# A two-layer cross network on one core: a second split slot in PSUM, and layer 0's last chunk made for two tiles at once

## The chip, the cores and the metric

The kernel runs on one core of a Trainium2 chip. TensorE (PE) multiplies matrices, VectorE (DVE), ScalarE (ACT) and GpSimd (POOL) work elementwise, and SyncE (SP) issues DMA transfers; each runs its own queue of instructions in order and waits on semaphores. The metric is the device time of one execution in microseconds. PSUM is the memory that PE writes its sums to; it has eight banks of 128 x 512 f32, all of which this kernel uses. DVE and ACT read it too; here GpSimd works on SBUF alone.

## The reference

512 samples pick one row of 64 numbers from each of 32 tables. The rows x0 (32 x 64 a sample) go through two layers of the kind

```
def _cin_layer(h, x0, W, b):
    z = einsum('bhd,bmd->bhmd', h, x0).reshape(bsz, H * M, d)
    return relu(einsum('bcd,oc->bod', z, W) + b[None, :, None])
out0 = _cin_layer(inputs, inputs, W0, b0)      # 32 x 32 products, 128 outputs
next_hidden, direct0 = out0[:, :64], out0[:, 64:]
direct1 = _cin_layer(next_hidden, inputs, W1, b1)   # 64 x 32 products, 128 outputs
z = sum(concatenate([direct0, direct1], axis=1), axis=-1)
```

and three dense layers (208 to 512 to 256 to 1) follow on z and 16 dense features. All is f32.

## The kernel before

The samples are cut into 64 tiles of 8, so that a tile's columns are N = 8 x 64 = 512. A step i (`body`) does layer 0 of tile i and layer 1 of tile t = i - 2 (LAG = 2); four steps are written out ahead of a loop unrolled by four. Nothing but the text sets the order of each engine's queue; where engines hand over to each other there are counting semaphores (`mult0_done` for DVE's products of layer 0, `prod0_done` for PE's reading of them, and so on).

A tile's rows are gathered by POOL (`emb`), stored by SP to `x_dram` twice over, and loaded again in the arrangements that the products need: `x4` (the common factor of layer 0), `s0` (the other factors, five rows of 512 a partition), `s1` (those of layer 1, eight slots). ACT copies x4 to the PSUM bank f0 (`fixed0`), and the hidden rows of layer 0, which go through `hid` and two DMA copies into `hid4`, to the two banks f1 (`fixed1`). DVE multiplies s0 by f0 and s1 by f1, so each of its products has one operand in PSUM and one in SBUF.

**Layer 0** uses the symmetry of its products and so has four full chunk halves and one half-used one. The four (`z0`, two DVE instructions of 128 x 1024) go to PE as exact f32 (`pairs0`, L576). The last chunk (`s0[:, buf, 4]`, weights `w04`) is split: DVE makes the product into the PSUM bank zv[:, 0] (`zv4`, L515), ACT rounds it to fp32r into `z04` (L414), DVE subtracts the two in the lower 64 partitions (`low0`, L522), and PE does a single matmul (`rest0`, L582).

**Layer 1** has eight slots of two halves. GROUPS gives their kinds. An *exact* slot is multiplied by PE in f32 (`exact1`, L593). A split slot is rounded by ACT to fp32r (`high`, L396 and L398), and the rest z - z_hi is made by POOL (kind *pool*, product in SBUF, L320) or by DVE (kind *vec*, product in the two PSUM banks zv, L478); PE then does three fp32r matmuls for each half, hi x hi, hi x w_lo and lo x hi (`split1`, L615). ACT also makes hid (`hidden`, L373) and the sums over each sample's 64 columns, eight instructions of 64 columns a tile for each layer (`sums0` L377, `sums1` L384).

Before, slots 0 and 1 are exact, 2, 3, 5, 6 and 7 pool, and 4 is vec. zv serves both slot 4 and the last chunk of layer 0 and is free for one when the other has been subtracted. PE's order in a step is pairs0, exact1, rest0, split1. PE cannot begin pairs0 of a tile until ACT has made hid and the sums of the tile before, as they read the same bank out0.

## Time and profile before

| | us |
|---|---|
| median of 3 executions | 1057.65 |
| lowest, highest | 1057.3, 1058.84 |
| the profiled execution | 1058.84 |
| its span in the profile | 1056.7 |

| engine | busy us in the span | share |
|---|---|---|
| PE, matmuls | 1022.6 | 97% |
| DVE | 909.5 | 86% |
| POOL | 890.1 | 84% |
| ACT | 861.0 | 81% |

An engine's busy time in a step can be set beside the time between two steps of PE. Durations in the profile overlap a little where one instruction starts while the one before still drains, so the distance from start to start is what a queue pays; a busy sum counts overlaps once.

### The profile page before, as it was taken

What the parts mean: (1) busy time and instruction counts of PE and PEld (TensorE: products, weight loads), DVE (VectorE), ACT (ScalarE), POOL (GpSimd) and SP (SyncE); (2) the same over time, 40 slices, a digit from 0 to 9 for tenths busy, and PEclk for the clock granted to TensorE, in tenths of its full rate; (3) what the DMA queues carried; (4) which work ended last, traced back from release to release, by engine and by line L of the source; (5) the groups of instructions that cost most, each with busy time, mean ns of one, the idle gap of its engine ahead of it and who ended that gap; (6) DMA issues with size and microseconds to landing.
All of it is one profiled execution on the core that took longest, in us unless ns stands there. A gap on an engine that the chain in (4) does not pass through costs nothing.

```text
span 1056.7 us, 15886 instructions
## 1 busy us (share of the span) xinstructions
PE 1022.6 (97%) x3453; PEld 652.1 (62%) x3453; DVE 909.5 (86%) x750; ACT 861.0 (81%) x2578; POOL 890.1 (84%) x514
## 2 busy tenths in 40 slices
PE   3699999999999999999999999999999999999998
PEld 2266666666666666666666666666666666666673
DVE  4689989999999999999999989999999998999760
ACT  2578888898898888889889888888988888898872
POOL 5289999888988988988898898889889889887871
PEclk9699999999999999999999999999999999999999
DMA  7899988888898888888889899888888888988420
GB/s 218 295 379 302 285 280 283 301 264 280 300 269 279 294 291 272 281 307 270 270 297 281 273 288 306 258 280 307 268 279 288 292 268 284 309 263 273 160 57 0
DMA packets 98640, 283.91 MB, mean 269 GB/s; under 512 B 13425, under 2 KB 30577, under 8 KB 82114
## 3 DMA queue, kind: packets, MB, share of 16 engines
q1 hardware_dynamic: 93298, 279.39, 81.8%
q0 software_dynamic: 4096, 4.20, 1.2%
q10 hardware_dynamic: 1232, 0.17, 0.1%
q8 instruction: 5, 0.08, 0.0%
q14 instruction: 9, 0.07, 0.0%
HBM read 241.77 MB, written 8.39 MB: 237 GB/s over the span
## 4 chain that ended last, share of the span: by engine, by line
PE 92%; POOL 2%; DMA 2%; ACT 2%; issue 1%; DVE 1%; POOLq 0%; SPq 0%; ACTq 0%
PE out L615 49%; PE out L576 21%; PE out L593 20%; POOL z_lo L320 2%; PE out L582 1%; PE f L637 1%; DMA s<-x_dram 1%; ACT z_hi L396 1%; DMA emb<-in_tables,idx 1%; POOL emb L300 0%; DMA x_dram<-emb 0%; ACT junk L384 0%; DVE z L495 0%; DVE z1x L495 0%; DMA idx<-in_ids 0%
## 5 line engine op out<-in xcount | busy, mean ns | idle before, releaser
L320 POOL TENSOR_TENSOR z_lo<-z,z_hi 128x1024 fp32r<-128x1024 f32 x320 | 757.5, 2397 | 100.4 <-ACT z_hi L396 99.4
L495 DVE TENSOR_TENSOR z<-s,f 128x2048 f32<-128x2048 f32 (+1 forms) x192 | 370.0, 1927 | 1.9
L396 ACT ACTIVATE z_hi<-z 128x2048 fp32r<-128x2048 f32 (+1 forms) x192 | 315.1, 1641 | 42.8 <-DVE z L495 40.5
L615 PE MATMUL out<-z_hi,w_hi 128*128 128x512 f32 x768 | 305.7, 398 | 2.2 <-POOL z_lo L320 2.1
L615 PE MATMUL out<-z_lo,w_hi 128*128 128x512 f32 x768 | 304.0, 396 | 0.0
L615 PE MATMUL out<-z_hi,w_lo 128*128 128x512 f32 x768 | 303.5, 395 | 0.0
L576 PE MATMUL out<-z,w0x 128*128 128x512 f32 x512 | 235.6, 604 | 13.1 <-ACT junk L377 8.2
L593 PE MATMUL out<-z1x,w1x 128*128 128x512 f32 x512 | 230.2, 592 | 0.0
L507 DVE TENSOR_TENSOR z<-s,f 128x1024 f32<-128x1024 f32 x128 | 155.5, 1221 | 61.0 <-PE out L576 51.1
L495 DVE TENSOR_TENSOR z1x<-s,f 128x1024 f32<-128x1024 f32 x128 | 155.1, 1221 | 43.0 <-ACT f L367 33.5
L615 PEld LDWEIGHTS out<-z_hi,w_hi 128*128 128x128 f32 x768 | 144.5, 188 | 51.6 <-issue 15.3
L593 PEld LDWEIGHTS out<-z1x,w1x 128*128 128x128 f32 x512 | 97.3, 190 | 121.7 <-issue 121.0
L576 PEld LDWEIGHTS out<-z,w0x 128*128 128x128 f32 x512 | 98.9, 194 | 114.5 <-issue 108.9
L615 PEld LDWEIGHTS out<-z_hi,w_lo 128*128 128x128 f32 x768 | 144.4, 188 | 35.3 <-issue 0.7
L615 PEld LDWEIGHTS out<-z_lo,w_hi 128*128 128x128 f32 x768 | 144.3, 188 | 35.0
L384 ACT ACTIVATE junk<-out,b_sb 128x64 f32<-128x64 f32 x512 | 151.7, 321 | 9.1 <-PE out L615 9.1
L377 ACT ACTIVATE junk<-out,b_sb 64x64 f32<-64x64 f32 x512 | 151.1, 308 | 1.6
L300 POOL DMA_INDIRECT emb<-in_tables,idx_now x120 | 115.9, 966 | 27.4 <-issue 21.6
L373 ACT ACTIVATE hid<-out,b_sb 64x512 f32<-64x512 f32 x64 | 43.9, 686 | 99.3 <-PE out L582 99.1
L384 ACT ACTIVATION_READ_ACCUMULATOR junk<-out,b_sb (+1 forms) x512 | 110.0, 215 | 0.0
L377 ACT ACTIVATION_READ_ACCUMULATOR junk<-out,b_sb (+1 forms) x512 | 101.3, 198 | 0.0
L495 DVE TENSOR_TENSOR zv<-s,f 128x1024 f32<-128x1024 f32 x64 | 78.6, 1229 | 2.1
(66 smaller groups left out, 513.9 us busy)
## 6 DMA issues: line engine op xcount, KB each, us to landing
s<-x_dram SPq DMA_DIRECT2D x128, 1024.0 KB, 7.7
s<-x_dram SPq DMA_DIRECT2D x128, 512.0 KB, 5.3
hid<-hid SPq DMA_DIRECT2D x128, 256.0 KB, 4.4
x<-x_dram SPq DMA_DIRECT2D x64, 256.0 KB, 4.0
s<-x_dram SPq DMA_DIRECT2D x64, 256.0 KB, 5.9
x_dram<-emb SPq DMA_DIRECT2D x63, 128.0 KB, 4.1
emb<-in_tables,idx_now POOLq DMA_INDIRECT x120, 5.4
z<-in_L_rec_W SPq DMA_DIRECT2D x1, 1024.0 KB, 5.6
```

What stands on the lines that cost most here:

```text
L300: pool.indirect_dma_start(emb[:, buf, j, :], None, table, bass.IndirectOffsetOnAxis(ap=indices.bitcast(U32), axis=0),).then_inc(gathered[b ...
L320: nc.gpsimd.tensor_tensor(z1_lo[:, s, :, :], z1[:, k, :, :], z1_hi[:, s, :, :].bitcast(F32), ALU.subtract).then_inc(lo_pool_done, 1)
L373: nc.scalar.activation(hid[:, :], out0[0:H, :], ACT.Relu, bias=b0_sb[0:H, :]).then_inc(hid_done, 1)
L377: done = nc.scalar.activation(junk[H:P, 0, r, :], out0[H:P, r * D:(r + 1) * D], ACT.Relu, bias=b0_sb[H:P, :], accum_out=zA[H:P, bass.ds(t ...
L384: done = nc.scalar.activation(junk[:, 1, r, :], out1[:, model % 2, r * D:(r + 1) * D], ACT.Relu, bias=b1_sb[:, :], accum_out=zB[:, bass.ds ...
L396: nc.scalar.activation(z1_hi[:, a:a + n, :, :], z1[:, k:k + n, :, :], ACT.Copy).then_inc(hi_pool_done, 1)
L495: nc.vector.tensor_tensor(dst, s1[:, mt % 2, j:j + n, :].unsqueeze(2).broadcast_to([P, n, 2, N]), f1[:, :, :].unsqueeze(1).broadcast_to([P ...
L507: nc.vector.tensor_tensor(z0[:, k, :, :], s0[:, buf, 2 * k:2 * k + 2, :], f0[:, :].unsqueeze(1).broadcast_to([P, 2, N]), ALU.mult).then_in ...
L576: last = nc.tensor.matmul(out0[:, :], w0x[:, 2 * k + h, :], z0[:, k, h, :], start=(k == 0 and h == 0), stop=False)
L582: nc.tensor.matmul(out0[:, :], w04[:, :], z04[:, :], start=False, stop=True).then_inc(prod0_done, 1)
L593: last = nc.tensor.matmul(out1[:, model % 2, :], w1x[:, j, h, :], z1x[:, j, h, :], start=(j == 0 and h == 0), stop=False)
L615: last = nc.tensor.matmul(out1[:, model % 2, :], w[:, s, h, :], z[:, s, h, :], start=False, stop=(j == C1 - 1 and h == 1 and n == 2))
```

## The change

Six things change.

1. Slot 1 is split instead of exact, and there are two vec slots: slot 0 exact, 1, 2, 4, 5 and 7 pool, 3 and 6 vec. Both vec slots use zv one after the other; the second one's subtraction stands in the next step's queue of DVE.
2. The last chunk of layer 0 is made once for two tiles, in the first step of each pair: 64 of its 128 rows belong to one tile and 64 to the other. Its common factor x4p and its other factor z4p are both loaded anew (`load_pair`, eight transfers of 32 partitions). ACT copies x4p to f0 after the four chunks of that tile have read f0 (`fixed4`), DVE multiplies z4p by it in place in SBUF (`mult4`), ACT rounds it into z04, DVE subtracts (`low0`, both operands now in SBUF), and each tile's matmul uses one of two versions of w04, whose rows for the other tile are zero.
3. zv no longer holds anything of layer 0.
4. ACT's order in a step is another: the sums of layer 1 stand between the roundings instead of ahead of them, and those of layer 0 right behind hid.
5. SP's first instructions are in another order; the second tile's store is SP's instead of ACT's; W1 is loaded ahead of the tiles.
6. DVE makes w1_lo before the first tile's products.

```
-GROUPS = [("exact", [0]), ("exact", [1]), ("pool", [2, 3]), ("vec", [4]), ("pool", [5, 6]), ("pool", [7])]
+GROUPS = [("exact", [0]), ("pool", [1, 2]), ("vec", [3]), ("pool", [4, 5]), ("vec", [6]), ("pool", [7])]
...
-        s0 = sb("s0", [P, 2, 5, N])
+        s0 = sb("s0", [P, 2, 4, N])
+        x4p = sb("x4p", [P, N])
+        z4p = sb("z4p", [P, N])
...
+            def load_pair(t, model):
+                base = base_of(t)
+                kept, used = [now(landed(t + a, model + a, UNROLL, STORES)) for a in range(2)], now(t)
+                for a in range(2):
+                    sp.wait_ge(stored[(model + a) % UNROLL], kept[a])
+                if model >= 2:
+                    sp.wait_ge(lo0_done, used)
+                for part in range(2):
+                    for a in range(2):
+                        p = part * H + a * R
+                        for dst, row in ((x4p, 0), (z4p, F // 2)):
+                            src = bass.AP(x_dram, base + (a * FF + row) * N, [[N, F // 2], [0, 2], [1, N]])
+                            sp.dma_start(dst[p:p + R, :], src).then_inc(pair_in, 16)
...
             store(0, 0)
-            sp.dma_start(w1, W1).then_inc(w1_in, 16)
+            store(1, 1)
             load0(0, 0)
+            load_pair(0, 0)
+            store(2, 2)
+            store(3, 3)
+            load0(1, 1)
...
                 if 0 <= model - 1 < TILES:
                     copies(i - 1, model - 1)
+                if model % 2 == 1 and model + 1 < TILES:
+                    load_pair(i + 1, model + 1)
...
-            act.wait_ge(gathered[1], GATHERS)
-            act.dma_start(bass.AP(x_dram, FF * N, ...
...
+            def fixed4(t):
+                act.wait_ge(pair_in, 64 * (t + 2))
+                act.wait_ge(mult0_done, 2 * t + 2)
+                nc.scalar.activation(f0[:, :], x4p[:, :], ACT.Copy).then_inc(f4_done, 2)
...
                 t, mt = i - LAG, model - LAG
-                if mt >= 2:
-                    sums1(t - 2, mt - 2)
                 if mt >= 1:
+                    high(t - 1, mt - 1, 4)
                     high(t - 1, mt - 1, 5)
                 if mt >= 0:
                     fixed1(t, mt)
+                if model < TILES and model % 2 == 0:
+                    fixed4(i)
                 if 1 <= model <= TILES:
                     hidden(i - 1, model - 1)
-                if model < TILES:
-                    act.wait_ge(mult0_done, 3 * i + 3)
+                    sums0(i - 1)
+                if model < TILES and model % 2 == 0:
+                    act.wait_ge(mult4_done, i + 2)
                     if model > 0:
                         act.wait_ge(prod0_done, 3 * i)
-                    nc.scalar.activation(z04[:, :], zv4, ACT.Copy).then_inc(hi0_done, 1)
-                if 1 <= model <= TILES:
-                    sums0(i - 1)
+                    nc.scalar.activation(z04[:, :], z4p[:, :], ACT.Copy).then_inc(hi0_done, 2)
                 if model + 1 < TILES:
                     fixed0(i + 1, model + 1)
                 if mt >= 0:
-                    for g in range(NE, GN - 1):
-                        high(t, mt, g)
+                    high(t, mt, 1)
+                    high(t, mt, 2)
+                if mt >= 2:
+                    sums1(t - 2, mt - 2)
+                if mt >= 0:
+                    high(t, mt, 3)
...
+                if mt >= 1:
+                    low(t - 1, 1)
+                def mult4():
+                    dve.wait_ge(f4_done, i + 2)
+                    nc.vector.tensor_tensor(z4p[:, :], z4p[:, :], f0[:, :], ALU.mult).then_inc(mult4_done, 2)
                 def low0():
-                    if model < TILES:
-                        dve.wait_ge(hi0_done, i + 1)
-                        nc.vector.tensor_tensor(z04[H:P, :], zv4[H:P, :], z04[H:P, :].bitcast(F32), ALU.subtract).then_inc(lo0_done, 1)
+                    dve.wait_ge(hi0_done, i + 2)
+                    nc.vector.tensor_tensor(z04[H:P, :], z4p[H:P, :], z04[H:P, :].bitcast(F32), ALU.subtract).then_inc(lo0_done, 2)
...
-                for g in range(3):
-                    mult1(t, mt, g)
-                low0()
+                mult1(t, mt, 0)
+                if first_of_pair:
+                    mult4()
+                mult1(t, mt, 1)
+                if first_of_pair:
+                    low0()
+                if mt > 0:
+                    dve.wait_ge(lo_vec_done, NV * t)
+                mult1(t, mt, 2)
...
                 mult1(t, mt, 3)
+                low(t, 0)
+                dve.wait_ge(lo_vec_done, NV * t + 1)
                 mult1(t, mt, 4)
-                low(t)
                 mult1(t, mt, 5)
```

How the queues stand, at three places. First PE, in the first step that does both layers (`out<-z,w0x` is pairs0, `z1x` exact1, `out<-z,w` rest0, `z_hi` and `z_lo` split1). Before:

```order
L576 MATMUL out<-z,w0x 128x512 x4
L593 MATMUL out<-z1x,w1x 128x512 x4
L582 MATMUL out<-z,w 128x512
L615 MATMUL out<-z_hi,w_hi 128x512
L615 MATMUL out<-z_hi,w_lo 128x512
```

and now:

```order
L615 MATMUL out<-z,w0x 128x512 x4
L632 MATMUL out<-z1x,w1x 128x512 x2
L621 MATMUL out<-z,w 128x512
L654 MATMUL out<-z_hi,w_hi 128x512
L654 MATMUL out<-z_hi,w_lo 128x512
```

Two of the four exact matmuls of layer 1 are gone, and the split matmuls behind them are 42 instead of 36.

Second DVE, in the third step (tile 2 of layer 0, tile 0 of layer 1), the first of a pair. Before:

```order
L507 TENSOR_TENSOR z0<-s0,f0 128x1024 x2
L515 TENSOR_TENSOR zv<-s0,f0 128x512
L495 TENSOR_TENSOR z1x<-s1,f1 128x1024 x2
L495 TENSOR_TENSOR z1<-s1,f1 128x2048
L522 TENSOR_TENSOR z04<-zv,z04 64x512
L495 TENSOR_TENSOR zv<-s1,f1 128x1024
L495 TENSOR_TENSOR z1<-s1,f1 128x2048
L478 TENSOR_TENSOR z1_lo<-zv,z1_hi 128x1024
L495 TENSOR_TENSOR z1<-s1,f1 128x1024
```

and now, with the semaphores that each waits for:

```order
L531 TENSOR_TENSOR z1x<-s1,f1 128x1024 [waits s1_in00,f1_done]
L551 TENSOR_TENSOR z4p<-z4p,f0 128x512 [waits f4_done]
L531 TENSOR_TENSOR z1<-s1,f1 128x2048
L554 TENSOR_TENSOR z04<-z4p,z04 64x512 [waits hi0_done]
L531 TENSOR_TENSOR zv<-s1,f1 128x1024
L531 TENSOR_TENSOR z1<-s1,f1 128x2048 [waits s1_in01]
L514 TENSOR_TENSOR z1_lo<-zv,z1_hi 128x1024 [waits hi_vec_done]
L531 TENSOR_TENSOR zv<-s1,f1 128x1024 [waits lo_vec_done]
L531 TENSOR_TENSOR z1<-s1,f1 128x1024
```

The last chunk's product has moved from behind z0 to behind slot 0, its subtraction reads z4p and z04, and zv is written twice in the step.

Third ACT, in the same step. Before (z is z04, the sums of layer 1 are not there yet):

```order
L367 ACTIVATE f<-hid 128x1024
L373 ACTIVATE hid<-out,b_sb 64x512
L414 ACTIVATE z<-zv 128x512
L377 ACTIVATE junk,zA<-out,b_sb 64x64 x8
L349 ACTIVATE f<-x 128x512
L396 ACTIVATE z_hi<-z 128x2048
```

and now:

```order
L398 ACTIVATE f<-hid 128x1024
L380 ACTIVATE f<-x4p 128x512
L404 ACTIVATE hid<-out,b_sb 64x512
L408 ACTIVATE junk,zA<-out,b_sb 64x64 x8
L447 ACTIVATE z<-z4p 128x512
L374 ACTIVATE f<-x 128x512
```

The copy of the shared factor stands ahead of hid, and z04's rounding stands behind the sums.

## Rows read from the trace of the kernel before

**Rows 1.** The page, part 1: busy us, share of span, instructions.

```profile
PE 1022.6 (97%) x3453; PEld 652.1 (62%) x3453; DVE 909.5 (86%) x750; ACT 861.0 (81%) x2578; POOL 890.1 (84%) x514
```

**Rows 2.** One stretch: busy us of each engine, clock, DMA share, GB/s.

```profile
core 0: us, PE busy (x) PEld busy (x) DVE busy (x) ACT busy (x) POOL busy (x), PEclk, DMA share, GB/s
500.00:515.50 15.50, 15.50 (x54) 10.00 (x53) 14.16 (x12) 13.31 (x42) 13.90 (x9) 1.00 0.87 272
```

**Rows 3.** Timeline of PE, 992 to 1057 us: start, length, what.

```profile
994.67 3.60 PE L576 MATMUL out<-z,w0x 128*128 128x512 f32 x8
998.11 3.60 PE L593 MATMUL out<-z1x,w1x 128*128 128x512 f32 x8
...
1001.78 0.40 PE L615 MATMUL out<-z_hi,w_hi 128*128 128x512 f32 x1
...
1010.18 3.60 PE L593 MATMUL out<-z1x,w1x 128*128 128x512 f32 x8
...
1037.39 0.40 PE L615 MATMUL out<-z_lo,w_hi 128*128 128x512 f32 x1
```

**Rows 4.** Groups of instructions, 200 to 860 us: busy, mean ns of one.

```profile
L320 POOL TENSOR_TENSOR z_lo<-z,z_hi 128x1024 fp32r<-128x1024 f32 x213 | 504.5, 2396 | 49.6 <-ACT z_hi L396 48.9
...
L478 DVE TENSOR_TENSOR z_lo<-zv,z_hi 128x1024 fp32r<-128x1024 f32 x43 | 52.4, 1218 | 0.0
...
L398 ACT ACTIVATE z_hi<-zv 128x1024 fp32r<-128x1024 f32 x43 | 44.3, 1030 | 1.0
...
L522 DVE TENSOR_TENSOR z<-zv,z 64x512 fp32r<-64x512 f32 x43 | 29.9, 695 | 1.4
L515 DVE TENSOR_TENSOR zv<-s,f 128x512 f32<-128x512 f32 x43 | 29.6, 689 | 0.0
```

**Rows 5.** Timeline of all engines, 500 to 534 us: start, length, what, idle before.

```profile
505.76 0.69 ACT L373 ACTIVATE hid<-out,b_sb 64x512 f32<-64x512 f32 x1 [1.76 <-PE out L582]
...
506.67 2.28 DVE L495 TENSOR_TENSOR z<-s,f 128x2048 f32<-128x2048 f32 x1
...
508.98 0.69 DVE L522 TENSOR_TENSOR z<-zv,z 64x512 fp32r<-64x512 f32 x1
...
509.71 1.23 DVE L495 TENSOR_TENSOR zv<-s,f 128x1024 f32<-128x1024 f32 x1
...
512.05 4.73 POOL L320 TENSOR_TENSOR z_lo<-z,z_hi 128x1024 fp32r<-128x1024 f32 x2 [1.13 <-ACT z_hi L396]
...
513.97 3.60 PE L576 MATMUL out<-z,w0x 128*128 128x512 f32 x8
...
517.60 1.22 DVE L507 TENSOR_TENSOR z<-s,f 128x1024 f32<-128x1024 f32 x1 [0.50 <-PE out L576]
...
518.74 0.69 DVE L515 TENSOR_TENSOR zv<-s,f 128x512 f32<-128x512 f32 x1
```

**Rows 6.** Waits, 200 to 860 us: who for whom, us, times, longest.

```profile
DVE z L507 <- PE out L576: 36.2, 84, 0.5
...
DVE z1x L495 <- ACT f L367: 10.7, 42, 0.7
...
DVE z1x L495 <- PE out L593: 5.3, 30, 0.2
```

**Rows 7.** Waits of SP's queue, 200 to 860 us.

```profile
SPq L248 <- ACT hid L373: 239.5, 42, 5.8
```

**Rows 8.** Timeline of PE, 0 to 100 us.

```profile
31.58 6.63 PE L576 MATMUL out<-z,w0x 128*128 128x512 f32 x8 [8.21 <-ACT junk L377]
...
62.91 3.60 PE L576 MATMUL out<-z,w0x 128*128 128x512 f32 x8
...
79.79 3.60 PE L576 MATMUL out<-z,w0x 128*128 128x512 f32 x8
```

**Rows 9.** Timeline of all engines, 7 to 32 us.

```profile
13.55 0.40 ACTq L342 DMA_DIRECT2D x_dram<-emb  x1
...
16.57 2.35 DVE L507 TENSOR_TENSOR z<-s,f 128x1024 f32<-128x1024 f32 x2 [7.33 <-ACT f L349]
```

**Rows 10.** The page, part 6: DMA issues, KB each, us to landing.

```profile
s<-x_dram SPq DMA_DIRECT2D x64, 256.0 KB, 5.9
```

More of the change, by code:

```diff
@@ L28 @@
 FIRST = LAG + 2
-GROUPS = [("exact", [0]), ("exact", [1]), ("pool", [2, 3]), ("vec", [4]), ("pool", [5, 6]), ("pool", [7])]
+GROUPS = [("exact", [0]), ("pool", [1, 2]), ("vec", [3]), ("pool", [4, 5]), ("vec", [6]), ("pool", [7])]
 GN = len(GROUPS)
 POOL_SLOTS = [j for kind, slots in GROUPS if kind == "pool" for j in slots]
-VEC = [slots[0] for kind, slots in GROUPS if kind == "vec"][0]
+VEC_SLOTS = [j for kind, slots in GROUPS if kind == "vec" for j in slots]
 POOL_GROUPS = [n for n in range(GN) if GROUPS[n][0] == "pool"]
@@ L265, in body @@
                     load0(2, 2)
-                    load1(0, 0, (1,))
-                    store(3, 3)
+                    load_pair(2, 2)
+                    load1(0, 0)
+                    return
+                if model == 2:
+                    copies(1, 1)
+                    load0(3, 3)
+                    load1(1, 1)
+                    store(4, 4)
                     return
@@ L500, in body @@
                 buf = model % 2
+                first_of_pair = model < TILES and model % 2 == 0
                 if model < TILES:
@@ L551, in _ @@
             pe.wait_ge(w0s_done, 2)
-            nc.tensor.transpose(f1[:, 1, 0:P], w04_flat, ident[:, :]).then_inc(transposed, 1)
-            pe.wait_ge(w1_in, 16)
+            for a in range(2):
+                last = nc.tensor.transpose(f1[:, 1, a * P:(a + 1) * P], w04_flat[:, a * P:(a + 1) * P], ident[:, :])
+            last.then_inc(transposed, 1)
             for n in range(C1 // 2):
@@ L580, in rest0 @@
             def rest0(i, model):
-                pe.wait_ge(lo0_done, i + 1)
-                nc.tensor.matmul(out0[:, :], w04[:, :], z04[:, :], start=False, stop=True).then_inc(prod0_done, 1)
+                pe.wait_ge(lo0_done, i + 2 - model % 2)
+                nc.tensor.matmul(out0[:, :], w04[:, model % 2, :], z04[:, :], start=False, stop=True).then_inc(prod0_done, 1)
             def exact1(t, model):
```

102 lines of the change are left out of this document (45 added, 57 removed).

## The prediction

> **What bounds the kernel now.** First the page's busy times: PE 97% of the span, the others 81 to 86% [rows 1]. Then one steady stretch, to see whether the missing 3% are there: PE is busy in all of the 15.50 us, DVE for 14.16, ACT 13.31, POOL 13.90, at a granted clock of 1.00 [rows 2]. So the 3% lie in the first and last tiles, and the period of a tile is the length of one PE step. Third, PE's rows near the end give that step's parts [rows 3]: layer 0's four exact chunk halves 994.67 to 998.11, 3.44 us; layer 1's two exact slots 3.43 and the one matmul of layer 0's last chunk 0.24 (998.11 to 1001.78, 3.67 together); then 36 split matmuls to 1010.18, 8.40, or 0.233 each. Sum 15.51. Steps that start at 79.79 and 994.67 [rows 8, 3] lie 914.9 us apart, 59 steps of 15.506: every one of them is that length, so nothing but PE sets it. Last the waits: those of the other engines (DVE for PE's reading of z0, POOL and ACT for each other) are spare time of 1.2 to 1.8 us a tile, not causes [rows 5, 6].
>
> **PE, per tile.** One slot leaves the exact form and joins the split one. An exact slot is half of 3.43, 1.72 us. A split slot is six matmuls, 6 x 0.233 = 1.40. The last chunk stays one matmul a tile. New step: 3.44 + 1.72 + 0.24 + 42 x 0.233 = 15.19, 0.315 less. Over 59 steps that is 18.6 us, if PE stays fed.
>
> **DVE, per tile.** Added: a second subtraction from zv, 1.218 us [rows 4]. Its eight products of layer 1 stay eight, in the same number of wide and narrow instructions. Removed: half of the last chunk's product and half of its subtraction, since both now serve two tiles, (0.689 + 0.695)/2 = 0.69 [rows 4]. Now DVE is occupied for 15.51 less its waits, 36.2 + 10.7 + 5.3 us over the 42.6 tiles of 200 to 860 us [rows 6], 1.23 a tile: 14.28. After: 14.28 + 1.22 - 0.69 = 14.81 of 15.19; in a pair, 15.5 in the first tile and 14.1 in the second, 29.6 of 30.38. The first runs 0.3 over, the second gives it back. The margin falls from 1.23 to 0.38 a tile and is the thin place of this forecast. The new product reads f0 in PSUM and z4p in SBUF like its neighbours; I take the old 0.69 for it and for the subtraction, whose operands are now both in SBUF. That form has no row; its nearest row, with zv in PSUM, took 0.695 [rows 4], and POOL's own with both operands in SBUF took 2.40 for 1024 elements against DVE's 1.22 with one in PSUM [rows 4]. If the form cost DVE that same ratio it would be 1.4 us; it could also be as short as 0.35, so 0.35 to 1.4 bounds it, or 0.35 less to 0.7 more a pair, and the upper end alone would use most of the margin.
>
> **ACT, per tile.** Added one rounding copy of zv, 1.03 [rows 4]; half a copy into f0 in, half a z04 copy of the same size out, near zero. 13.31 + 1.03 = 14.34 of 15.19. The sums move behind two roundings. **POOL** has the same five subtractions and two gathers: 13.90 and about 0.6 between gathers, 14.5 of 15.19.
>
> **Do the hand-offs fit?** An engine below its period can still stall another, so I lay out the first tile of a pair by the new order, T being the start of PE's step. DVE's second z0 product starts at T + 3.63 now (517.60 less 513.97) [rows 5] and will again, for PE's first part is unchanged. Start to start a narrow DVE instruction takes 1.14 (517.60 to 518.74), a wide one 2.3 (506.67 to 508.98), the half ones 0.73 (508.98 to 509.71) [rows 5]. Then: subtraction of the last tile's second zv slot at T + 4.8, slot 0 at 5.9, the shared product at 7.1, slots 1 and 2 at 7.8, the shared subtraction at 10.1, slot 3 at 10.8, slots 4 and 5 at 12.0, subtraction of slot 3 at 14.3, slots 6 and 7 at 15.5 and 16.7. ACT: f0 with the shared factor at T + 4.9; hid at 5.6, since the last chunk's matmul ends 1.72 earlier than now (7.3 by the row at 505.76); sums to 8.6; z04 to 9.2; next f0 to 9.8; rounding of slots 1 and 2 from 10.1 to 12.0, of slot 3 to 13.0, sums to 15.3, of 4 and 5 to 17.2. Each is in time: the shared factor at 5.5 for DVE at 7.1; z04 at 9.2 for 10.1; slot 3's rounding at 13.0 for 14.3. POOL takes 4.73 for slots 1 and 2 [rows 5] from 12.0, gathers, then three more at the same rate for 4, 5 and 7, done at about T + 26.3; PE wants slot 7 at T + 15.19 + 5.39 + 8.40 = 29.0. 2.7 us are left. So PE stays the bound.
>
> **SP.** Per pair, two s0 issues go and eight of x4p and z4p come, 6 more at 0.54 to 0.65 each, 3.9 us, ahead of the store and the loads of the next tile. They fall where SP waits now for hid, 239.5 us over 42 tiles, 5.7 each [rows 7]. First issue at about T + 7.7, last at T + 12.5; even with the 5.9 us that the load of s0's fifth row takes to land [rows 10] they are there at 18.4, and ACT wants them at T + 15.19 + 4.9 = 20.1, DVE not before 22.3. The bytes are those of before.
>
> **First and last steps.** Before, the second tile's PE step starts at 31.58 (after 8.21 us of waiting for ACT's sums, and layer 0 takes twice its usual time, 6.63), the fourth's at 62.91 and the fifth's at 79.79 [rows 8]. In the new order ACT is no longer held until 13.55 by its own store [rows 9], but SP is, so tile 0's first load goes out later; DVE makes the low weights, seven small subtractions, ahead of z0, whose start I put at 19 to 21 in place of 16.57 [rows 9]. The second tile needs no z04, so ACT's sums come sooner and its PE step at an estimated 27 to 29 rather than 31.58. Then the eight pieces of the second pair stand ahead of s1's first load, and push it by some 4 us. The two cancel within what I can tell; I leave the step at 62.91 where it is, and give it 3 us either way. The step from 62.91 lasted 16.88, 1.37 more than the steady 15.51, POOL's subtractions being late by that; POOL now gets slot 1 as its first work instead of slot 2, so I count 15.19: 1.7 us gained. At the end, three steps without cover differ: each of the last three PE steps, from 994.67 on, is 0.32 shorter, 1.0 together; they ran from 994.67 to 1037.6, 42.9 us, where their parts (15.51, 11.84, and 11.84 with 3.4 of the dense layer inside) sum to 42.6, so a wait of some 0.3 stays or goes. I count 1.2. The dense layers behind 1037.39 [rows 3] are untouched.
>
> **The sum.** 18.6 + 1.7 + 1.2 = 21.5 us. Span 1056.7 - 21.5 = 1035.2; with the 2.1 us around it, 1037.3 for the profiled execution of 1058.84; that one lies 1.2 above the median of 1057.65, so **1036**. With 3 us for the start and 2 for the end: 1031 to 1041.
>
> **Rival 1, the slower side: the shared subtraction waits for POOL.** Both of its operands are in SBUF, and so are both of POOL's in each of its five subtractions; no steady DVE instruction of before had that, each had one operand in PSUM, so no row shows whether the two get in each other's way. If DVE had to sit out a whole POOL subtraction, 2.40 us, once a pair, the pair would take 29.6 + 2.4 = 32.0, 16.0 a tile: 59 x 0.49 = 29 us more, less 3 from start and end, about **1084**. It decides from 1.4 us of waiting (31.02 less 29.6). Against it: by the layout the subtraction comes at T + 10.1, and POOL's last one of the step before ends at T + 10.4 to 11.1, after which POOL sits idle until about 12.0, as it does now for 1.13 [rows 5]; so the wait is 0.3 to 1.0, inside the margin of 0.8. Waiting moves DVE into that gap, not into the next POOL run.
> The rule behind this rival is the Trainium skill's, SBUF — State Buffer, section "Who interferes with whom": a DVE instruction with two SBUF inputs contends with a GpSimd instruction that reads SBUF, and the later of the two is blocked for the whole of the other. By that rule alone the result would be 1084 at worst phase and 1036 at the phase laid out above.
>
> **Rival 2, DVE as the bound.** Hand-offs or waits of this kind cost 0.8 to 1.4 a pair. At 1.2 the pair takes 30.8, 15.4 a tile, and 0.11 x 59 = 6.5 plus 2.9 are left of the gain: about **1048**. For it: the margin is 0.8 of 30.4. Against: DVE runs some 10 us ahead of PE's need, so only the mean counts.
>
> **Rival 3, the pieces land late.** Eight pieces of 32 partitions have no row. If they went one behind the other at over 1.9 us each, the last would come later than T + 23, the shared product would hold DVE's queue in front of slots 1 to 7 for over 1.4 us, and the pair would pass 31.02. At 2.2 us each DVE would lose 3.6 a pair: 33.2, 16.6 a tile, 59 x 1.1 less 3 is 62 us more, **1120**. The nearest row speaks against it: a load of four times a piece's bytes takes 5.9 us from issue to landing, with others in flight beside it [rows 10].
>
> **Chances.** Forecast, PE bound: 0.68. A better start than 1031: 0.04. Rival 2, 1041 to 1055: 0.14. Within 0.2% (2.1 us, about what a measurement of this kernel can tell from no change): 0.04. Rival 1 in full: 0.07; rival 3: 0.03. So faster 0.86, same 0.04, slower 0.10. 1030 to 1048 holds the first two and half of rival 2, 0.79.
>
> **What the new profile would show.** Right: a step of PE of 15.19, busy in all of it, DVE at 14.7 to 14.8, no wait of PE for POOL or DVE between the fourth and the 64th tile. Rival 1: the shared subtraction long, or a gap before it, 2 us and more. Rival 2: PE idle before a split matmul or before z0's in each second step. Rival 3: ACT idle before the shared factor. Wrong start: the fourth tile's step not at 60 to 66 us.

## The result and the profile after

| | us |
|---|---|
| changed kernel, median of 18 executions | 1055.11 |
| lowest, highest | 1052.68, 1057.88 |
| kernel before, beside it, median of 18 | 1058.34 |
| ratio, 95% interval | 0.9970, 0.9963 to 0.9977 |
| the profiled execution, its span | 1056.61, 1054.8 |

The kernel is faster, but by 3 us where 21.5 were forecast, and 1055 lies outside the range of 1030 to 1048. First the busy times of the changed kernel, the page's part 1:

```profile
PE 1013.3 (96%) x3582; PEld 672.3 (64%) x3582; DVE 977.3 (93%) x755; ACT 905.4 (86%) x2642; POOL 904.5 (86%) x514
```

PE has 9 us less to do than in [rows 1] and still 96% of the span. DVE has gone from 909.5 to 977.3. A long steady stretch and one of two tiles, busy times of each engine, as in [rows 2]:

```profile
200.00:860.00 660.00, 659.90 (x2362) 440.89 (x2360) 654.38 (x472) 599.41 (x1762) 607.91 (x343) 1.00 0.85 287
500.00:530.90 30.90, 30.89 (x112) 20.68 (x111) 30.69 (x23) 28.10 (x83) 28.34 (x16) 1.00 0.84 284
```

PE still looks full, but that reading deceives: a split matmul has a row of 0.40 us [rows 3] where the next one can start 0.233 on, so gaps under 0.17 us stay hidden, and DVE is busy for 99% of the stretch. What is wrong stands in the groups of 200 to 860 us, busy time and mean ns of one, that answer to [rows 4]:

```profile
L346 POOL TENSOR_TENSOR z_lo<-z,z_hi 128x1024 fp32r<-128x1024 f32 x215 | 509.9, 2401 | 32.7 <-ACT z_hi L427 28.1 <-POOL idx_now L339 3.9
...
L514 DVE TENSOR_TENSOR z_lo<-zv,z_hi 128x1024 fp32r<-128x1024 f32 x86 | 104.8, 1218 | 0.0
...
L554 DVE TENSOR_TENSOR z<-z4p,z 64x512 fp32r<-64x512 f32 x22 | 57.0, 2590 | 2.6 <-ACT z L447 1.9
...
L551 DVE TENSOR_TENSOR z4p<-z4p,f 128x512 f32<-128x512 f32 x22 | 15.0, 680 | 0.0
```

The zv subtraction costs 1.218 us and the shared product 0.680, as forecast. The shared subtraction (L554) takes 2.59 us where the old one took 0.695. What it does in these 2.59 us is in the timeline of DVE and POOL around one pair's first step (start, length, what, idle before), followed to the next pair:

```profile
507.64 7.16 POOL L346 TENSOR_TENSOR z_lo<-z,z_hi 128x1024 fp32r<-128x1024 f32 x3
...
510.41 2.28 DVE L531 TENSOR_TENSOR z<-s,f 128x2048 f32<-128x2048 f32 x1
...
512.76 2.60 DVE L554 TENSOR_TENSOR z<-z4p,z 64x512 fp32r<-64x512 f32 x1
514.73 0.67 POOL L339 COPY idx_now<-idx 128x2 int32 x1
515.39 1.23 DVE L531 TENSOR_TENSOR zv<-s,f 128x1024 f32<-128x1024 f32 x1
...
526.90 2.28 DVE L531 TENSOR_TENSOR z<-s,f 128x2048 f32<-128x2048 f32 x1
...
529.30 1.92 ACT L427 ACTIVATE z_hi<-z 128x2048 fp32r<-128x2048 f32 x1 [0.93 <-DVE z L531]
...
529.78 0.19 POOL L339 COPY idx_now<-idx 128x2 int32 x1
...
531.30 2.38 POOL L346 TENSOR_TENSOR z_lo<-z,z_hi 128x1024 fp32r<-128x1024 f32 x1 [1.33 <-ACT z_hi L427]
...
543.53 2.58 DVE L554 TENSOR_TENSOR z<-z4p,z 64x512 fp32r<-64x512 f32 x1 [0.17 <-ACT z L447]
545.46 0.69 POOL L339 COPY idx_now<-idx 128x2 int32 x1
546.14 1.23 DVE L531 TENSOR_TENSOR zv<-s,f 128x1024 f32<-128x1024 f32 x1
```

Three things are to be seen. L554 starts at 512.76 while POOL is in its run of three subtractions, and ends at 515.36, 0.63 us after POOL has gone on to its next instruction (514.73): it has waited for the end of POOL's instruction and then done its own work. POOL's copy of two index columns, which starts behind that run, takes 0.67 us beside L554 and 0.19 at 529.78, where nothing of the kind runs on DVE. And the next L554 stands in the same place 30.77 us later, though PE needs 30.38 for a pair. The rule that the prediction named for its first rival, the Trainium skill's, SBUF — State Buffer, section "Who interferes with whom", says that of a DVE instruction with two SBUF inputs and a GpSimd instruction that reads SBUF one is blocked until the other is done. By these rows the trace agrees, in both directions.

The start is off too. PE's first part of each step (timeline of PE, 0 to 104 us), with ACT's rows behind it, against [rows 8]:

```profile
31.34 5.37 PE L615 MATMUL out<-z,w0x 128*128 128x512 f32 x8 [3.30 <-ACT junk L408]
...
47.34 6.00 PE L615 MATMUL out<-z,w0x 128*128 128x512 f32 x8 [10.40 <-ACT junk L408]
...
69.46 3.60 PE L615 MATMUL out<-z,w0x 128*128 128x512 f32 x8
...
89.55 1.98 PE L632 MATMUL out<-z1x,w1x 128*128 128x512 f32 x4 [1.31 <-ACT junk L415]
...
97.97 0.50 PE L654 MATMUL out<-z_hi,w_hi 128*128 128x512 f32 x1 [0.60 <-POOL z_lo L346]
```

```profile
43.47 0.60 ACT L380 ACTIVATE f<-x4p 128x512 f32<-128x512 f32 x1 [7.29 <-DMA z4p<-x_dram]
44.09 0.68 ACT L404 ACTIVATE hid<-out,b_sb 64x512 f32<-64x512 f32 x1
```

The fourth step starts at 69.46, where the prediction left it at 62.91 and said 60 to 66. ACT's copy of the shared factor waits 7.29 us for the pieces of the second pair; hid and the sums stand behind it in ACT's queue, and PE waits 10.40 us for the sums. Part of this varies from one execution to the next: in the profiles of e1, e4, e5, e10 and e11 below, whose first two steps are ordered as here, the third step starts at 44.84 to 46.13 and the fourth at 66.93 to 68.10, so this execution had the latest start of the six.

At the end, too, PE has a new wait for ACT's sums, those of layer 1, in the last step (timeline of PE, 992 to 1056 us):

```profile
1020.68 1.98 PE L632 MATMUL out<-z1x,w1x 128*128 128x512 f32 x4 [0.82 <-ACT junk L415]
```

**Where the 19.6 us are** that the span of 1054.8 has over the forecast 1035.2: 6.6 in the fourth step's start; 2.4 in the step from 84.65 to 102.27, which took 17.62 and has PE's waits of 1.31 and 0.60 above; 9.7 in the 58 steps from 102.27 to 992.99, which took 890.72, or 15.357 each instead of 15.19; 0.9 behind them. The step between, 69.46 to 84.65, took 15.19.

### The profile page after: what moved, and what is told of

The parts are those of the page before. It is cut to its first block, busy times and chain, and to the rows that moved or that the text cites. A ratio compares the mean times of both kernels' runs of the same rounds, so it can differ in the third digit from the quotient of the medians.

```text
span 1054.8 us, 16824 instructions
## 1 busy us (share of the span) xinstructions
PE 1013.3 (96%) x3582; PEld 672.3 (64%) x3582; DVE 977.3 (93%) x755; ACT 905.4 (86%) x2642; POOL 904.5 (86%) x514
## 4 chain that ended last, share of the span: by engine, by line
PE 84%; DVE 4%; POOL 3%; issue 2%; DMA 2%; ACT 2%; SPq 2%; POOLq 0%; ACTq 0%; DVEq 0%
PE out L654 53%; PE out L615 18%; PE out L632 9%; POOL z_lo L346 3%; DVE z L531 2%; PE out L621 1%; DMA z4p<-x_dram 1%; SPq L250 1%; DVE z_lo L514 1%; DVE zv L531 1%; PE f L676 1%; POOL emb L326 1%; DMA emb<-in_tables,idx 0%; DVE z1x L531 0%; ACT junk L415 0%
## 5 line engine op out<-in xcount | busy, mean ns | idle before, releaser
L654 PE MATMUL out<-z_hi,w_hi 128*128 128x512 f32 x896 | 358.7, 400 | 4.2 <-POOL z_lo L346 4.1
L654 PE MATMUL out<-z_lo,w_hi 128*128 128x512 f32 x896 | 354.3, 395 | 0.0
L654 PE MATMUL out<-z_hi,w_lo 128*128 128x512 f32 x896 | 354.1, 395 | 0.0
L654 PEld LDWEIGHTS out<-z_lo,w_hi 128*128 128x128 f32 x896 | 168.4, 188 | 40.7
L654 PEld LDWEIGHTS out<-z_hi,w_lo 128*128 128x128 f32 x896 | 168.5, 188 | 40.0 <-issue 0.7
L429 ACT ACTIVATE z_hi<-zv 128x1024 fp32r<-128x1024 f32 x128 | 134.1, 1048 | 50.9 <-DVE zv L531 50.1
L544 DVE TENSOR_TENSOR z<-s,f 128x1024 f32<-128x1024 f32 x128 | 150.4, 1215 | 11.4 <-DMA s<-x_dram 10.9
L531 DVE TENSOR_TENSOR zv<-s,f 128x1024 f32<-128x1024 f32 x128 | 157.1, 1228 | 3.2
L514 DVE TENSOR_TENSOR z_lo<-zv,z_hi 128x1024 fp32r<-128x1024 f32 x128 | 155.9, 1218 | 3.8 <-ACT z_hi L429 3.6
L632 PE MATMUL out<-z1x,w1x 128*128 128x512 f32 x256 | 123.0, 603 | 2.1 <-ACT junk L415 2.1
L632 PEld LDWEIGHTS out<-z1x,w1x 128*128 128x128 f32 x256 | 46.3, 189 | 68.7 <-issue 60.4
```

The costliest lines, as they stand in the source:

```text
L429: nc.scalar.activation(z1_hi[:, a, :, :], zv[:, :, :], ACT.Copy).then_inc(hi_vec_done, 1)
L514: nc.vector.tensor_tensor(z1_lo[:, a, :, :], zv[:, :, :], z1_hi[:, a, :, :].bitcast(F32), ALU.subtract).then_inc(lo_vec_done, 1)
L531: nc.vector.tensor_tensor(dst, s1[:, mt % 2, j:j + n, :].unsqueeze(2).broadcast_to([P, n, 2, N]), f1[:, :, :].unsqueeze(1).broadcast_to([P ...
L544: nc.vector.tensor_tensor(z0[:, k, :, :], s0[:, buf, 2 * k:2 * k + 2, :], f0[:, :].unsqueeze(1).broadcast_to([P, 2, N]), ALU.mult).then_in ...
L632: last = nc.tensor.matmul(out1[:, model % 2, :], w1x[:, j, h, :], z1x[:, j, h, :], start=(j == 0 and h == 0), stop=False)
L654: last = nc.tensor.matmul(out1[:, model % 2, :], w[:, s, h, :], z[:, s, h, :], start=False, stop=(j == C1 - 1 and h == 1 and n == 2))
```

## The experiments

Each was timed beside the kernel before, whose medians were 1057.25 to 1058.54.

### What makes the subtraction long

**e1: one operand in PSUM.**

```
-nc.vector.tensor_tensor(z04[H:P, :], z4p[H:P, :], z04[H:P, :].bitcast(F32), ALU.subtract)
+nc.vector.tensor_tensor(z04[H:P, :], f1[H:P, 0, :], z04[H:P, :].bitcast(F32), ALU.subtract)
```

> The changed kernel with one operand replaced: the shared subtraction reads the 64 x 512 block of f1, in PSUM, in the place of z4p in SBUF. The values of layer 0's last chunk are therefore wrong; size, place in the queue and waits are those of the changed kernel. Theory A (two SBUF operands make DVE sit out GpSimd's running subtraction): the instruction falls from a mean of 2.59 us to 0.69, a pair on DVE from 30.77 to 28.9, PE becomes the bound and its step goes from a mean of 15.36 to 15.19; about 58 x 0.17 = 10 us less, some 1045 us. Rival B (whatever DVE does at that place waits 1.9 us, for instance for z04 from ScalarE or for a slow write of fp32r): the instruction stays at 2.59 us and the time at 1055.

1045.63 us, ratio 0.9879 (0.9862 to 0.9896), span 1044.0. Group of 200 to 860 us, and its place behind the start of PE's step and beside POOL's copy:

```profile
L554 DVE TENSOR_TENSOR z<-f,z 64x512 fp32r<-64x512 f32 x22 | 15.3, 695 | 0.7
```

```profile
498.08 3.60 PE L615 MATMUL out<-z,w0x 128*128 128x512 f32 x8
...
508.03 0.69 DVE L554 TENSOR_TENSOR z<-f,z 64x512 fp32r<-64x512 f32 x1
508.56 0.17 POOL L339 COPY idx_now<-idx 128x2 int32 x1
```

It runs beside POOL's last subtraction, which ends at 508.56, without waiting for it: 0.695 in the mean of 22. PE's steps are 15.19 and PE is busy for all 660 us. One operand of one half-size instruction is worth 9.5 us of 1055.

**e2: the same, computing the right values.** The product goes into f0's bank instead of z4p, and the rounding and the subtraction read it there; ACT's next f0 has to wait for the subtraction (`lo0_done` for `mult4_done`) and moves behind the rounding of slots 1 and 2.

```
-nc.vector.tensor_tensor(z4p[:, :], z4p[:, :], f0[:, :], ALU.mult).then_inc(mult4_done, 2)
+nc.vector.tensor_tensor(f0[:, :], z4p[:, :], f0[:, :], ALU.mult).then_inc(mult4_done, 2)
...
-nc.vector.tensor_tensor(z04[H:P, :], z4p[H:P, :], z04[H:P, :].bitcast(F32), ALU.subtract).then_inc(lo0_done, 2)
+nc.vector.tensor_tensor(z04[H:P, :], f0[H:P, :], z04[H:P, :].bitcast(F32), ALU.subtract).then_inc(lo0_done, 2)
```

> The changed kernel with the shared product written in place into f0, in PSUM, instead of into z4p: ScalarE rounds it from f0 and DVE subtracts f0 and z04, so that one operand is in PSUM. The next common factor can be copied to f0 only after the subtraction, so on ScalarE it is moved behind the rounding of slots 1 and 2. Theory A: the subtraction takes 0.69 us, PE steps are 15.19 us, 1045 us as with the operand exchanged. Rival C (f0, now held longer, becomes the new wait): DVE's first z0 product of each second step waits for f0 by 0.3 us or more and PE's mean step stays at 15.3 or above, 1050 us or more.

1044.61, ratio 0.9880 (0.9864 to 0.9897); the subtraction takes 0.695 and PE's steps are 15.19, so f0, now held longer, does not hold up PE. What e1 gained was not a gain from reading other data.

**e3: the form put into the kernel before.** Both operands of the last chunk's subtraction (L522) are in SBUF, once a tile. The kernel leaves the last chunk's remainder out, so its values are wrong.

```
-nc.vector.tensor_tensor(z04[H:P, :], zv4[H:P, :], z04[H:P, :].bitcast(F32), ALU.subtract)
+nc.vector.tensor_tensor(z04[H:P, :], wtA[H:P, :], z04[H:P, :].bitcast(F32), ALU.subtract)
```

> The kernel before with one operand replaced: its subtraction of layer 0's last chunk, once a tile, reads 64 x 512 zeros in SBUF (wtA) in the place of zv in PSUM, so the last chunk's remainder is wrong. By the trace of before the subtraction begins 0.55 us after the start of GpSimd's third subtraction of a row of three (508.98 against 508.4), which ends at 510.8. Theory A: it takes 1.8 + 0.6 = 2.4 us in place of 0.695; DVE's 14.28 us a tile become 16.0, above PE's 15.51, and the kernel is slower by up to 60 x 0.5 = 30 us, 1088 us; if its phase moves out of GpSimd's way, less. Rival B: 0.695 us and no change of the time.

1072.42, ratio 1.0135 (1.0118 to 1.0152):

```profile
L522 DVE TENSOR_TENSOR z<-wtA,z 64x512 fp32r<-64x512 f32 x42 | 49.1, 1168 | 1.3
```

0.695 has become 1.17 in the mean, and the kernel loses 15 us; 2.4 and up to 1088 us had been expected. So the instruction needs no shared chunk to be slow. How long it takes depends on when in POOL's run it comes: one by one the rows of 200 to 860 us go from 0.69 to 1.66, and each that comes during it ends about 0.6 us after POOL has gone on. In all 64 tiles it is 0.47 x 64 = 30 us longer, and the kernel about half of that.

**e4: the same instruction in POOL's pause.** Only the place in DVE's queue changes: behind slot 3's product.

```
-                if first_of_pair:
-                    low0()
                 if mt > 0:
                     dve.wait_ge(lo_vec_done, NV * t)
                 mult1(t, mt, 2)
+                if first_of_pair:
+                    low0()
```

> The changed kernel with the shared subtraction one place later in DVE's queue, behind slot 3's product instead of ahead of it; nothing else. In the changed kernel it reaches the head of the queue at 512.76 and GpSimd's subtraction ends at 514.73; 1.14 us later it would wait 0.8 instead of 1.9. Theory A (the wait lasts to the end of GpSimd's current instruction): it takes about 1.5 us, or 0.69 once PE is the bound and it falls into GpSimd's pause; a pair on DVE is below 29.7, PE's step 15.19, about 1045 us. Rival B (a fixed price of this form of instruction while GpSimd works): it stays at 2.59 and the time at 1055. Rival D: it meets the next row of GpSimd's subtractions, as long as now or longer, same time or slower.

1044.22, ratio 0.9870 (0.9854 to 0.9886), span 1042.8. Timeline of DVE and POOL:

```profile
504.33 0.17 POOL L339 COPY idx_now<-idx 128x2 int32 x1
504.90 0.69 DVE L554 TENSOR_TENSOR z<-z4p,z 64x512 fp32r<-64x512 f32 x1
...
505.85 2.42 POOL L346 TENSOR_TENSOR z_lo<-z,z_hi 128x1024 fp32r<-128x1024 f32 x1 [1.35 <-ACT z_hi L427]
```

It comes 0.40 us behind POOL's copy, is done in 0.69, and POOL's next run starts 0.26 later. Both operands are in SBUF and it costs nothing. e1, e2 and e4 agree within 1.4 us and lie 9.5 to 10.9 below the changed kernel. The 58 steps that took 890.72 us there, from the sixth on, take 880.83 in e4 (98.96 to 979.79), so the wait is behind all of the 9.7 us of the steady part; what else is missing is in the first and last steps.

### Why the wait is 1.9 and not 0.3 to 1.0

In e1, where nothing waits, T (the start of PE's step) is 498.08; the subtraction comes at T + 9.95 and POOL's last one ends at T + 10.5. The prediction had 10.1 and 10.4 to 11.1. So at the pace of PE the wait should be as small as it said, inside the margin. Two explanations were open: that a bad start had put the pipeline into a slow course that then keeps itself, or that the wait grows from any beginning.

**e5: a late PE.** Eight exact matmuls that change nothing, some 6.9 us, ahead of PE's fourth step, so that the other engines are far ahead and PE alone sets the pace.

```
+                    if model == 3 and k == 0:
+                        for _ in range(8):
+                            nc.tensor.matmul(out0[:, :], w0x[:, 0, :], z0[:, 0, 0, :], start=True, stop=True)
```

> The changed kernel with eight useless exact matmuls (some 6.9 us of TensorE) at the start of its fourth step, nothing else; the sum is begun anew behind them, so the output stays that of the reference. In the run with the operand exchanged the shared subtraction stands at T + 9.95 and GpSimd's last subtraction ends at T + 10.5, so under theory A it would wait 0.6 there; in the changed kernel it waits 1.9, because DVE itself sets the pace. Theory A1 (the long wait keeps itself up: a DVE that is late for one step meets GpSimd 1.9 us before its end in every second step, and one that TensorE holds back does not): with TensorE late at the start, the subtraction is 1.0 to 1.3 us in the steady part, the steps are 15.19, and 3 to 4.5 us net at the start are paid for by some 9 later: about 1050, faster than the changed kernel in spite of more work. Rival E (the wait is 1.9 wherever DVE starts, and only DVE's own sum counts): mean step 15.36, the same 1055 or, if the stall adds, up to 1060.

1057.79, ratio 0.9987 (0.9976 to 0.9998), where about 1050 had been expected. PE's steps are 15.19 from 74.97 on until 211.64, and meanwhile, in the timeline of DVE:

```profile
84.91 0.69 DVE L554 TENSOR_TENSOR z<-z4p,z 64x512 fp32r<-64x512 f32 x1
...
115.28 1.18 DVE L554 TENSOR_TENSOR z<-z4p,z 64x512 fp32r<-64x512 f32 x1
...
145.66 1.58 DVE L554 TENSOR_TENSOR z<-z4p,z 64x512 fp32r<-64x512 f32 x1
...
176.03 2.00 DVE L554 TENSOR_TENSOR z<-z4p,z 64x512 fp32r<-64x512 f32 x1
...
206.40 2.40 DVE L554 TENSOR_TENSOR z<-z4p,z 64x512 fp32r<-64x512 f32 x1
...
236.97 2.64 DVE L554 TENSOR_TENSOR z<-z4p,z 64x512 fp32r<-64x512 f32 x1 [0.18 <-ACT z L447]
```

The starts lie 30.37 apart, PE's beat, but each takes 0.4 us longer than the one before. So the long wait is not a bad start that keeps itself up: the first wait is 0.49, inside the 0.3 to 1.0 that the prediction said, and it grows by itself until it is that of the changed kernel. Where the 0.4 comes from stands between two of these, all engines:

```profile
115.83 0.68 POOL L339 COPY idx_now<-idx 128x2 int32 x1
116.49 1.23 DVE L531 TENSOR_TENSOR zv<-s,f 128x1024 f32<-128x1024 f32 x1
...
130.40 1.92 ACT L427 ACTIVATE z_hi<-z 128x2048 fp32r<-128x2048 f32 x1 [0.51 <-DVE z L531]
...
132.40 2.42 POOL L346 TENSOR_TENSOR z_lo<-z,z_hi 128x1024 fp32r<-128x1024 f32 x1 [0.64 <-ACT z_hi L427]
...
146.63 0.65 POOL L339 COPY idx_now<-idx 128x2 int32 x1
147.27 1.23 DVE L531 TENSOR_TENSOR zv<-s,f 128x1024 f32<-128x1024 f32 x1
```

This is a loop. From the instruction behind the shared subtraction (116.49) DVE works without a pause until the product of slots 1 and 2 of the next tile: ACT starts on it at 130.40, 13.91 later. ACT's rounding takes 2.00 to POOL's start. POOL's five subtractions and two gathers end at 146.63, 14.23 on. The next shared subtraction ends just behind them, and DVE goes on at 147.27, 0.64 later. Together 30.78. In the changed kernel, at 515.39, 529.30, 531.30, 545.46 and 546.14 of its timeline above, the four parts are 13.91, 2.00, 14.16 and 0.68: 30.75, with a wait of 1.9 instead of 0.5. The loop does not contain the wait, and PE is not in it. It takes 0.4 more than PE's 30.37, so it falls behind by 0.4 a pair until it sets the pace.

**e8: a longer PE step.** One useless matmul of 128 columns, first in each PE step.

```
+                    if k == 0:
+                        nc.tensor.matmul(out0[:, 0:P], w0x[:, 0, :], z0[:, 0, 0, 0:P], start=True, stop=True)
```

> The changed kernel with one useless exact matmul of 128 columns more in each step of TensorE (some 0.2 us, begun anew behind it, so the output stays); nothing else. The run with the stall showed the wait of the shared subtraction growing by 0.4 us from pair to pair (1.18, then 1.58 us for the instruction) although TensorE set the pace at first: what DVE is late in a pair's first step delays GpSimd's last subtraction of the next, which delays DVE again. Theory H (a feedback with gain one: the wait grows while a pair leaves DVE less time than it needs, 0.4 us too little): with 0.4 us more a pair the growth stops, the instruction stays at 1.0 to 1.6 us in the steady part, and the step is 15.4. Rival I (the wait ends at 1.9 in any case): 2.59 us in the steady part, step 15.4. Either way about 1058 us.

One execution, 1058.6. PE's step is 15.41, 30.82 a pair, 0.05 above the loop. L554 in the timeline of DVE:

```profile
236.25 2.62 DVE L554 TENSOR_TENSOR z<-z4p,z 64x512 fp32r<-64x512 f32 x1 [0.17 <-ACT z L447]
...
575.17 2.37 DVE L554 TENSOR_TENSOR z<-z4p,z 64x512 fp32r<-64x512 f32 x1
...
760.13 2.07 DVE L554 TENSOR_TENSOR z<-z4p,z 64x512 fp32r<-64x512 f32 x1
...
945.16 1.70 DVE L554 TENSOR_TENSOR z<-z4p,z 64x512 fp32r<-64x512 f32 x1
```

From 144 to 390 us it stays at 2.6 and the subtractions come 30.79 apart in the mean, about the loop's pace. From there on they come 30.83 apart, PE's pace, and it shrinks, by 0.30 in the six pairs from 575 to 760: 0.05 a pair, the difference of 30.82 and 30.77. The wait neither settled at the 1.0 to 1.6 expected nor stayed.

**e10 and e11: the loop made shorter and longer, with the same instructions.** In both the shared subtraction stays where the change put it. e10, in the second step of each pair only:

```
-                if mt >= 1:
+                if mt >= 1 and first_of_pair:
                     low(t - 1, 1)
...
                 mult1(t, mt, 1)
                 if first_of_pair:
                     low0()
+                if mt >= 1 and not first_of_pair:
+                    low(t - 1, 1)
```

> The changed kernel, the shared subtraction at its own place with both operands in SBUF; in the second step of each pair alone, DVE makes the second zv slot's subtraction behind the product of slots 1 and 2 instead of ahead of slot 0. DVE has the same instructions. A later look at the two traces (changed kernel, and the one with extra matmuls at the start) suggests a loop: from the end of the shared subtraction DVE needs 13.9 us to the product of slots 1 and 2 of the odd step, ACT 2.0 to round it, POOL 14.2 for its five subtractions and two gathers, and the next shared subtraction ends 0.6 behind POOL: 30.77 us, whether the wait was 0.5 or 1.9. Loop theory: the moved subtraction takes 1.13 out of it, 29.6 is less than the 30.38 that PE needs for a pair, so PE sets the pace again: PE busy all 660 us between 200 and 860, shared subtraction under 1.5 us and not growing, about 1045 us. Rival, DVE's own sum as the bound (its instructions and the wait for POOL add up to 30.77 whatever the order): nothing changes, 2.6 us and 1055.

1045.60, ratio 0.9896 (0.9874 to 0.9917), span 1040.9. Window and group of 200 to 860 us:

```profile
200.00:860.00 660.00, 660.00 (x2393) 450.68 (x2392) 639.93 (x479) 617.24 (x1783) 617.38 (x349) 1.00 0.84 289
```

```profile
L554 DVE TENSOR_TENSOR z<-z4p,z 64x512 fp32r<-64x512 f32 x22 | 26.5, 1207 | 0.7
```

PE sets the pace again. The subtraction still waits, 0.5 us, and this costs nothing that can be told from e4: the state that the prediction described. It is reached from a long wait: one by one the instruction takes 2.47 us at 109.67, 1.51 at 230.43 and 1.13 to 1.21 from 260 to 860. Between 140 and 231 us the subtractions come 29.89 to 30.06 apart, so the loop is shorter than PE's 30.38; one as short as the expected 29.6 was not seen. e11 makes slot 3's product ahead of slots 1 and 2 in the same steps:

```
-                mult1(t, mt, 1)
+                if model % 2 == 0:
+                    mult1(t, mt, 1)
...
                 mult1(t, mt, 2)
+                if model % 2 == 1:
+                    mult1(t, mt, 1)
```

with ACT's rounding of slots 1 and 2 waiting for both.

> The changed kernel, with one swap in the second step of each pair alone: DVE makes slot 3's product (1.14 us start to start) ahead of slots 1 and 2 instead of behind them; ACT's order stays. No engine gets more work. Loop theory: the swap puts 1.14 us into the loop of 30.77, which becomes 31.9 a pair, 15.95 a tile; 29 pairs by 1.14 are 33 us, so about 1088; should ACT's or POOL's spare time take up part of it, not under 1070. Rival, DVE's own sum as the bound: 1055 within 3, since DVE's queue holds the same instructions.

1089.58, ratio 1.0302 (1.0282 to 1.0321). Timeline of PE, one pair of steps:

```profile
499.84 3.60 PE L618 MATMUL out<-z,w0x 128*128 128x512 f32 x8
...
515.14 3.60 PE L618 MATMUL out<-z,w0x 128*128 128x512 f32 x8
...
531.67 3.60 PE L618 MATMUL out<-z,w0x 128*128 128x512 f32 x8
```

31.83 a pair, where 30.77 + 1.14 = 31.91 was expected, and 34.5 us more than the changed kernel. Exchanging two products of one queue costs 3%, and moving one subtraction past two products gives back 0.9%. DVE's own sum as the bound is excluded by both.

### The first steps

**e7: the changed kernel with other first steps.** SP issues the first load of s1 ahead of the second pair's pieces; in the third step ACT makes hid, the sums and the rounding of slots 1 and 2 ahead of the shared factor, and DVE makes the shared product behind that of slot 3, the shared subtraction behind that of slots 4 and 5.

```
                     load0(2, 2)
-                    load_pair(2, 2)
                     load1(0, 0)
+                    load_pair(2, 2)
...
-                if model < TILES and model % 2 == 0:
+                if model < TILES and model % 2 == 0 and model != 2:
                     fixed4(i)
...
+                if model == 2:
+                    high(t, mt, 1)
+                    fixed4(i)
```

> The same other order of the first steps on the changed kernel itself, whose shared subtraction keeps its place behind slots 1 and 2 in all later steps. Theory F without A1: the start gains 3 to 6 us, the steady steps stay at 15.36, about 1051. With A1: if DVE now comes to the fifth step ahead of TensorE's reading of z0, it stays in the fast course, steps of 15.19 and about 1041; if it comes late, 1051. Rival G: 1055.

1051.85, ratio 0.9939 (0.9923 to 0.9954). The fourth PE step starts at 63.94 instead of 69.46 (66.93 to 68.10 in the other executions with the old first steps). SP's, ACT's and DVE's orders were changed together, so what each gives is not shown. The shared subtraction takes 2.58 afterwards as before: the start does not touch the loop.

**e6: e7 and e4 together.**

> On the version with the shared subtraction behind slot 3's product, the first steps in another order: in the third step SP loads slot data (s1) ahead of the second pair's eight pieces, ScalarE makes hid, the sums and the rounding of slots 1 and 2 ahead of the copy of the shared factor, and DVE makes the shared product behind slot 3 and its subtraction behind slots 4 and 5. Theory F (the start lost 4 to 6 us because ScalarE stood at the copy of the shared factor until 43.5 with hid of tile 1 behind it, and SP had the pieces ahead of s1): the fourth step of TensorE starts at 60 to 63 us in place of 66.9, and the time falls by 3 to 6 us to about 1040. Rival G (the loss is in the loads of tiles 0 and 1, ahead of all this): start and time stay at 66.9 and 1044.

1041.33, ratio 0.9835 (0.9816 to 0.9853), span 1040.1. Timeline of PE:

```profile
41.20 6.71 PE L623 MATMUL out<-z,w0x 128*128 128x512 f32 x8 [3.29 <-ACT junk L408]
...
63.77 3.60 PE L623 MATMUL out<-z,w0x 128*128 128x512 f32 x8
```

The third step starts 3.6 us earlier than in e4 and the fourth 3.2, and the time is 2.9 lower. This is the fastest version that was run: 17.2 us below the kernel before, 13.8 below the changed kernel. The two edits give 10.9 (e4) and 3.3 (e7) alone, 14.2 in sum.

**e9: one more exchange at the start.** On e6, SP's loads of s0 and s1 also go ahead of the copies of hid.

```
-                    copies(0, 0)
                     load0(2, 2)
                     load1(0, 0)
+                    copies(0, 0)
                     load_pair(2, 2)
```

> On the version with the other first steps and the later subtraction, SP's second step begins with the loads of s0 and x4 for tile 2 and of s1 for tile 0, ahead of the copies of hid, which wait until 27.7 us; the pair's pieces stay last. Theory J (loads queued behind a wait for hid set the start): s0 of tile 2, for which DVE waited 8.6 us, comes before DVE can use it, slot data of tile 0 at about 34 in place of 41.8, GpSimd's first subtraction at 42 to 44 in place of 47.3, TensorE's fourth step at 60 to 61 in place of 63.8, and the time falls by 2 to 4 us to about 1038. Rival K (TensorE's first three steps at half its clock set the start): fourth step at 63 or later, 1041.

1042.56, ratio 0.9867 (0.9851 to 0.9884), not told apart from e6. The fourth step starts at 61.35, 2.4 us earlier and near the 60 to 61 expected, but the next two steps take 17.5 and 19.7 us, and nothing is left of it: 1038 had been expected.

## Why the prediction was right and wrong, step by step

**Right: PE's step.** 15.19 was forecast and is what PE does where it is fed: the step from 69.46 to 84.65 of the changed kernel, all of them in e5 until 211, and e1, e2, e4, e6 and e10 throughout 200 to 860 us.

**Right, or too high: the sums of the other engines.** In e4 DVE waits for PE 30.0 of 660 us, so it is occupied 14.50 of 15.19 (660 us hold 43.45 tiles) against 14.81 forecast: the spare time was 0.69 a tile and not 0.38, and the kernel missed its time all the same. ACT is busy 616.55 / 43.45 = 14.19 against 14.34, POOL 605.74 / 43.45 = 13.94 plus its gaps, against 13.90 plus gaps. The shared product took 0.680, and the shared subtraction by itself 0.69, the value chosen between 0.35 and 1.4.

**Right: the pieces.** Each lands 2.3 or 2.5 us after its issue, beside the next ones in flight, the page's part 6:

```profile
x4p<-x_dram SPq DMA_DIRECT2D x128, 64.0 KB, 2.5
z4p<-x_dram SPq DMA_DIRECT2D x128, 64.0 KB, 2.3
```

They were not one behind the other, and no ACT row waits for them in 200 to 860 us. The third rival did not happen. In the third step z4p's pieces took 3.3 to 5.3 us, still inside the 5.9 that the prediction allowed.

**Wrong: the first rival's answer.** The mechanism was named, its place and its first size were right (T + 9.95 for T + 10.1, a first wait of 0.49 for 0.3 to 1.0). The step that failed is the sentence that the wait is "inside the margin of 0.8" and that "Waiting moves DVE into that gap, not into the next POOL run". (Its own upper end, 1.0, lies outside 0.8; but 0.49 was inside, and the kernel was slow all the same.) The layout held the end of POOL's run fixed to PE's step and compared the wait with DVE's spare time in a pair. Both were the wrong thing to look at. DVE's spare time is where it waits for PE, at z0 of the pair's first step, ahead of the subtraction; behind the subtraction it has none for 13.9 us. So a late subtraction made the next tile's slots 1 and 2 late, these made POOL's run late, and POOL's run made the next subtraction end late. The price was not wait against margin but 30.77 against 30.38, with no use for the size of the wait. The prediction's own figures would have given it: 13.9 for DVE from slot 3 to the product of the next tile's slots 1 and 2 at the start-to-start times, 1.9 for ACT's rounding, 14.3 for POOL (12.0 to 26.3) and 0.7 for the subtraction are 30.8. e10 shows the layout itself to be possible: with a loop below 30.38 the same wait of 0.5 stays for good. The size of the first rival was wrong in turn: a whole POOL subtraction a pair, 2.40 and 1084 us; it was 1.9 in the steady part and the pair 30.77. The second rival has the pair nearly right, 30.8, and with it 1048, to which the first steps add the rest; but this is a coincidence of numbers, for its cause, DVE's own sum as the bound, is excluded by e10 and e11.

**Wrong: the start.** "The two cancel within what I can tell; I leave the step at 62.91": it came at 69.46, and the 1.7 us counted for the next step did come there (15.19), but the step behind took 17.62. The second tile's step, put at 27 to 29, came at 31.34: ACT's copy of the first pair's factor waits 6.63 us for its pieces, until 24.59, and the first tile's last chunk, its hid and its sums come behind it. The prediction counted how long the eight pieces hold SP's queue, and not that ACT's copy of the shared factor, which waits for them, stands ahead of hid in ACT's queue, for which in turn PE waits. e7, which moves that copy behind hid and the pieces behind s1's load, starts the fourth step 3.0 to 5.5 us earlier, and its time is 3.3 lower. Some 1.4 to 2.5 of the 6.6 us are the late start of this one execution.

**Wrong by 1.0 us: the end.** From the start of the last full step to the end it took 61.81 us (992.99 to 1054.8) and before 62.03 (994.67 to 1056.7), so 0.2 were gained where 1.2 were counted. Each of these steps has less to do for PE, as forecast; but in the last one PE waits 0.82 us for ACT's sums of layer 1, which the change put behind two roundings (they start at 1018.16, behind roundings at 1015.43 and 1017.26). The prediction's sum for the end has no such wait.

## What to carry to other kernels

When an instruction may have to wait for another engine, do not weigh the wait against the spare time of its queue, but follow the queues from the end of that instruction back to itself through the engine that it waits for, and compare the sum with the period of the bound; spare time counts only if it lies on that way. Nearly all of this loop could have been added up from durations of the kernel before. The cure is then an order, not less work: out of the loop (e10), into the other engine's pause (e4), or an operand elsewhere (e1, e2).
